# A state-space and a neighbour-sum stage whose outputs, norms and expert preparation are done per group

### What does this kernel compute?

```python
# stage 4: state space, 2048 rows in 16 chunks of 128; D_INNER = 256
Y = (Y_diag + Y_off + xh * D[:, None]).reshape(Bsz, L, D_INNER)
Y = Y * jax.nn.silu(z)
Y = Y * jax.lax.rsqrt(jnp.mean(Y * Y, axis=-1, keepdims=True) + EPS) * norm_w
out = Y @ W_out
return out @ W_lin + b_lin
# stage 5: neighbour mean. h = layernorm(x); x += h @ w_own + bias + (adj @ (h @ w_nb)) / row sums of adj
# stage 6: 8 experts of width 512, the best 2 of a row weighted by softmax
# layernorm: (x - mean) / sqrt(var + 1e-5)
```

### Which lines change?

The state-space groups are unrolled. In group g the outputs of group g-1, their norm statistics and the first step of the next norm are put between the chunks. Square roots and reciprocals of this part become an add and a power of -0.5 on Pool, four columns at a time. The normed rows of stage 5 go into y_rows instead of the ring. The neighbour sums are unrolled too, and between them stand the norm of stage 6, its gate products and the split of hT, each a group or two behind. Pool's split of the expert weights now waits for VectorE's addition of the own part, ahead of the sums.

```diff
+        def norm_pool(pool, n, c):
+            tiles = slice(4 * c, 4 * c + 4)
+            pool.wait_ge(S("mean_var"), NT * n + 4 * (c + 1))
+            pool.tensor_scalar(std[:, tiles], mean_var[:, tiles, 1], EPS, None, ALU.add).then_inc(S("std"), 1)
+            pool.wait_ge(S("std"), NG * n + c + 1)
+            pool.tensor_tensor(rstd[:, tiles], std[:, tiles], power[:, :], ALU.pow).then_inc(S("rstd"), 1)
...
         def norm_vector(dve, n, c):
-            dve.wait_ge(S("std"), NG * n + c + 1)
-            dve.reciprocal(rstd[:, tiles], std[:, tiles]).then_inc(S("rstd"), 1)
+            if n != 4:
+                dve.wait_ge(S("std"), NG * n + c + 1)
+                dve.reciprocal(rstd[:, tiles], std[:, tiles]).then_inc(S("rstd"), 1)
...
         def moe_pool(pool, L, before_x):
             pool.wait_ge(S("x_updates"), before_x)
+            if L == "L2":
+                pool.wait_ge(S("g_own"), NG)
...
         def mamba_groups(eng, body):
-            with eng.Fori(0, NG - 1) as g:
-                body(g, False)
-            body(NG - 1, True)
+            for g in range(NG):
+                body(g, g == NG - 1)
...
         def mamba_scalar(act, n):
                 if not last:
                     tanh(g, 3)
                     rows(g)
+                if g:
+                    norm_scalar(act, n + 1, g - 1)
                 copy_turned(3)
                 tail(3)
-            act.wait_ge(S("m_square"), NT + 2)
-            act.activation(sumsq[:, :], sumsq[:, :], ACT.Sqrt, scale=1.0 / DI, bias=EPS).then_inc(S("m_rms"), 1)
+            norm_scalar(act, n + 1, NG - 1)
...
         def mamba_pool(pool, n):
+                    if i == 1 and g:
+                        roots(g - 1)
+                    if i == 3 and g:
+                        norm_pool(pool, n + 1, g - 1)
+            def roots(g):
+                tiles = slice(4 * g, 4 * g + 4)
+                on_chunk(pool, g, "m_square", 3)
+                pool.tensor_scalar(sumsq[:, tiles], sumsq[:, tiles], 1.0 / DI, EPS, ALU.mult, ALU.add)\
+                    .then_inc(S("m_rms"), 1)
+                pool.wait_ge(S("m_rms"), g + 1)
+                pool.tensor_tensor(sumsq[:, tiles], sumsq[:, tiles], power[:, :], ALU.pow).then_inc(S("m_rms_inv"), 1)
...
         def mamba_vector(dve, n):
+                    if g:
+                        if i == 1:
+                            add_outputs(g - 1)
+                        if i == 2:
+                            norm_stats(dve, n + 1, g - 1)
+                        if i == 3:
+                            norm_vector(dve, n + 1, g - 1)
...
+            add_outputs(NG - 1)
+            norm_stats(dve, n + 1, NG - 1)
+            norm_vector(dve, n + 1, NG - 1)
...
         def sage_tensor(pe, n):
+            for c in range(NG):
+                if c >= 2:
+                    pe.wait_ge(S("hT"), NG * n + c - 1)
+                norm_tensor(pe, n, c, 6 + c % 2)
+                if c:
+                    inputs(c - 1)
...
+                if q == 2 and c >= 1:
+                    if c >= 3:
+                        pe.wait_ge(S("gate_sums"), NG + c - 2)
+                    norm_tensor(pe, n + 1, c - 1, 4 + (c - 1) % 2)
+                if q == 0 and c >= 2:
+                    gates(pe, 1, n + 1, c - 2, 4 + c % 2)
...
         def sage_scalar(act, n):
+            for c in range(NG):
+                norm_turned(act, n, c, 6 + c % 2)
             for c in range(NG):
                 act.wait_ge(S("g_in"), 4 * c + 4)
                 act.copy(four(sage_y[:, 4 * c:4 * c + 4, 0:D]), group_of(c)[:, :, :, 0:D]).then_inc(S("g_y1"), 1)
+            for c in range(NG):
+                norm_std(act, n + 1, c)
+                norm_scalar(act, n + 1, c)
+                norm_turned(act, n + 1, c, 4 + c % 2)
+                hT_high(act, n + 1, c)
...
         def sage_vector(dve, n):
+                if q == 0 and c >= 1:
+                    norm_vector(dve, n + 1, c - 1)
+                if q == 1 and c >= 2:
+                    gate_sums(dve, 1, c - 2, 4 + c % 2)
+                    hT_low(dve, 1, c - 2)
+                if q == 3:
+                    norm_stats(dve, n + 1, c)
```

More of the change, by code:

```diff
@@ L62, in program @@
                   "s_st": ("g_y", 9), "s_stT": ("g_y1", 4), "s_mixed": ("g_rec", 16),
-                  "s_x_bias": ("g_sums", 16), "s_temp": ("g_x_bias", 1), "s_weights": ("g_x", 18),
+                  "s_x_bias": ("g_sums", 16), "s_temp": ("g_x_bias", 1), "s_weights": ("g_x", 16),
                   "logits_loaded": ("gat_loaded", 32), "s_loaded": ("bias_loaded", 16), "m_halved": ("value_w", 2),
@@ L89, in program @@
         shift = sb("shift", [P, NT])
+        power = sb("power", [P, 4])
         gat_pack = sb("gat_pack", [P, 902])
@@ L260, in norm_row @@
         def norm_row(n, i):
+            if n == 4:
+                return y_rows[:, i, :]
             return h_all[:, i, :] if n == 7 else h_ring[:, i % 8, :]
@@ L279, in norm_ring_free @@
         def norm_ring_free(eng, n, c):
-            if c >= 2:
+            if c >= 2 and n != 4:
                 eng.wait_ge(S("h_turned"), NT * n + 4 * (c - 1))
@@ L314, in norm_turned @@
             act.copy(hT[:, c * 512:(c + 1) * 512], ps[:, bank, :]).then_inc(S("hT"), 1)
[L316 to L335, removed]
         def hT_ready(eng, n, c=NG - 1):
@@ L694, in moe_tensor @@
             per = len(items)
-            if L == "L2":
-                for c in range(NG):
-                    gates(pe, m, n, c, c % 2)
             pe.wait_ge(S("gate_sums"), NG * (m + 1))
@@ L770, in moe_scalar @@
             per = len(items)
-            if L == "L2":
-                for c in range(NG):
-                    hT_high(act, n, c)
             act.wait_ge(S("moe_loaded"), 16 * 9)
@@ L821, in moe_vector @@
             m1, m2, k1 = (topm[:, q, :] for q in range(3))
[L822 to L825, removed]
             dve.wait_ge(S("gate_sums"), NG * (m + 1))
@@ L1166, in mamba_scalar, with mamba_pool @@
             mamba_groups(act, body)
-            act.wait_ge(S("m_square"), NT + 2)
-            act.activation(sumsq[:, :], sumsq[:, :], ACT.Sqrt, scale=1.0 / DI, bias=EPS).then_inc(S("m_rms"), 1)
-        def mamba_pool(pool):
+            norm_scalar(act, n + 1, NG - 1)
+        def mamba_pool(pool, n):
             pool.wait_ge(S("m_dA"), 1)
@@ L1203, in body @@
                         tri_times(g, i + 2)
+                    if i == 1 and g:
[9 more added lines that the diff above has]
+                pool.tensor_tensor(sumsq[:, tiles], sumsq[:, tiles], power[:, :], ALU.pow).then_inc(S("m_rms_inv"), 1)
+            pool.memset(power[:, :], -0.5).then_inc(S("power"), 1)
+            pool.wait_ge(S("power"), 1)
             tri_times(0, 0)
@@ L1207, in mamba_pool @@
             mamba_groups(pool, body)
+            roots(NG - 1)
+            norm_pool(pool, n + 1, NG - 1)
         def mamba_vector(dve, n):
@@ L1336, in body, with add_outputs @@
                     mix(g, 4)
-            mamba_groups(dve, body)
[L1339 to L1346, removed]
+            def add_outputs(g):
+                if g == 0:
+                    dve.wait_ge(S("m_x_bias"), 1)
+                dve.wait_ge(S("m_rms_inv"), g + 1)
+                on_chunk(dve, g, "m_y_rows", 3)
+                for i in range(4 * g, 4 * g + 4):
+                    dve.scalar_tensor_tensor(x[:, i, :], y_rows[:, i, :], sumsq[:, i:i + 1], x[:, i, :],
+                                             ALU.mult, ALU.add).then_inc(S("x_updates"), 1)
+            mamba_groups(dve, body)
+            add_outputs(NG - 1)
+            norm_stats(dve, n + 1, NG - 1)
+            norm_vector(dve, n + 1, NG - 1)
         def add_to_rows(pool, n, bias, name, loaded, count):
@@ L1360, in sage_tensor, with inputs @@
             pe.wait_ge(S("sage_loaded"), 16 * 2)
[L1361 to L1364, removed]
+            def inputs(c):
+                hT_ready(pe, n, c)
+                for i in range(4 * c, 4 * c + 4):
+                    pe.matmul(ps[:, i // 2, (i % 2) * 2 * D:(i % 2 + 1) * 2 * D], hT[:, i * P:(i + 1) * P],
+                              sage_w[:, :], start=True, stop=True).then_inc(S("g_in"), 1)
+            for c in range(NG):
[4 more added lines that the diff above has]
+                    inputs(c - 1)
+            hT_ready(pe, n, NG - 1)
+            inputs(NG - 1)
             pe.wait_ge(S("g_y"), 2 * NG + 1)
             pe.wait_ge(S("g_own"), 1)
[L1367 to L1373, removed]
+            for i in range(NT):
+                b, c, q = i % 2, i // 4, i % 4
+                if i >= 2:
+                    pe.wait_ge(S("g_x"), i - 1)
+                for j in range(NT):
+                    mm = pe.matmul(ps[:, b, 0:PW], adjT[:, j, i * P:(i + 1) * P],
+                                   sage_y[:, j, 0:PW], start=(j == 0), stop=(j == NT - 1))
+                mm.then_inc(S("g_sums"), 1)
+                if q == 2 and c >= 1:
[4 more added lines that the diff above has]
```

(39 more changed lines are left out.)

### What does the profiler show before the change?

The page is one execution under the profiler, slowest core; times in us unless marked ns, Lnnn a source line. Parts: engine busy times, 40 slices in busy tenths (PEclk is TensorE's granted clock), DMA queues, the critical chain, the costliest instruction groups (busy, mean ns, idle before and its releaser), DMA issues.

```text
span 1055.9 us, 15985 instructions
## 1 busy us (share of the span) xinstructions
PE 894.3 (85%) x4997; PEld 711.7 (67%) x4997; DVE 789.2 (75%) x1629; ACT 607.0 (57%) x1127; POOL 192.8 (18%) x175
## 2 busy tenths in 40 slices
PE   5997989969977788857968999999889999766568
PEld 4996777769943445434547777777589999622447
DVE  4896998758966786664357999999748899589541
ACT  5795788777654443332034888888686878234120
POOL 2001133100023445401020211121000000056400
PEclk9998999989996887667977999999979999789768
DMA  9910332000000000010001111220000000300001
GB/s 198 212 29 1 116 129 99 1 1 2 2 0 1 1 0 0 1 40 1 0 0 46 61 60 60 100 80 12 1 1 2 2 2 2 136 21 0 1 0 40
DMA packets 29399, 38.37 MB, mean 36 GB/s; under 512 B 4672, under 2 KB 25808, under 8 KB 27280
## 3 DMA queue, kind: packets, MB, share of 16 engines
q1 hardware_dynamic: 21024, 29.28, 8.4%
q0 software_dynamic: 8320, 8.39, 4.8%
HBM read 44.87 MB, written 1.18 MB: 44 GB/s over the span
## 4 chain that ended last, share of the span: by engine, by line
PE 66%; DVE 19%; issue 6%; ACT 4%; DMA 3%; POOL 2%; DVEq 0%; SPq 0%; ACTq 0%; POOLq 0%
PE ps L447 22%; PE ps L703 18%; PE ps L1371 4%; DVE h_parts L865 3%; DVE big L875 2%; DMA adjT<-in_adjT 2%; PE ps L1059 2%; DVE big L1251 2%; PE ps L1571 2%; PE ps L309 1%; DVE stats L269 1%; PE ps L422 1%; PE ps L990 1%; PE ps L385 1%; PE ps L670 1%
## 5 line engine op out<-in xcount | busy, mean ns | idle before, releaser
L447 PE MATMUL ps<-G,big 128*128 128x129 f32 x2048 | 239.9, 279 | 5.9 <-DVE big L572 5.8
L447 PEld LDWEIGHTS ps<-G,big 128*128 128x128 f32 x2048 | 236.4, 195 | 7.1 <-DVE big L572 5.2
L572 DVE SCALAR_TENSOR_TENSOR big<-big,F,adjT 128x512 f32<-128x512 f32 x256 | 184.9, 748 | 35.2 <-PE ps L447 13.8
L703 PE MATMUL ps<-hT_parts,w_parts 128*128 128x512 f32 x576 | 165.8, 399 | 8.1 <-POOL w_parts L897 5.6
L508 ACT ACTIVATE big<-ps,KF 128x512 f32<-128x512 f32 x256 | 159.5, 698 | 22.3 <-DVE big L572 18.7
L703 PE MATMUL ps<-h_parts,w_parts 128*128 128x512 f32 x576 | 163.9, 394 | 6.2 <-DVE h_parts L865 6.2
L865 DVE TENSOR_TENSOR h_parts<-big,h_parts 128x512 fp32r<-128x512 f32 x192 | 150.0, 782 | 1.1
L875 DVE TENSOR_TENSOR big<-big 128x512 f32<-128x512 f32 x192 | 138.0, 722 | 13.3 <-ACT big L790 10.7
L790 ACT ACTIVATE big<-ps,b_T 128x512 f32<-128x512 f32 x192 | 131.2, 687 | 19.1 <-PE ps L703 17.6
L783 ACT CAST h_parts<-big 128x512 fp32r<-128x512 f32 x192 | 118.3, 616 | 34.3 <-DVE big L875 34.0
L703 PEld LDWEIGHTS ps<-hT_parts,w_parts 128*128 128x128 f32 x576 | 110.2, 193 | 35.4 <-issue 6.6
(11 more groups left out here) (296 smaller groups left out, 1209.4 us busy)
## 6 DMA issues: line engine op xcount, KB each, us to landing
big<-comb_L SPq DMA_DIRECT2D x14, 1024.0 KB, 4.8
adjT<-in_adjT POOLq DMA_DIRECT2D x8, 1024.0 KB, 31.3
expert_in<-in_L_ffn_W SPq DMA_DIRECT2D x16, 256.0 KB, 5.1
adjT<-in_L_hyinT SPq DMA_DIRECT2D x1, 2336.0 KB, 10.3
expert_in<-in_L_ffn_W SPq DMA_DIRECT2D x16, 128.0 KB, 4.1
x<-in_x SPq DMA_DIRECT2D x4, 256.0 KB, 4.1
adjT<-in_L_hyoutT SPq DMA_DIRECT2D x1, 1024.0 KB, 6.6
out<-x SPq DMA_DIRECT2D x4, 256.0 KB, 2.3
```

Source lines behind the costliest of these rows:

```text
L447: mm = pe.matmul(ps[:, b0 + i // 2, i % 2 * VC:(i % 2 + 1) * VC], PR[:, j % SLOTS, i * P:(i + 1) * P], G[:, sign, j, :], start=(j == 0 and ...
L572: dve.scalar_tensor_tensor(PR[:, j % SLOTS, :], scaled[:, j % AHEAD, :], F[:, sign, j:j + 1], adjT[:, j, c * 512:(c + 1) * 512], ALU.min i ...
L703: mm = pe.matmul(out, w[p], xs[q], start=flags["first"] and step == 0, stop=flags["first"] and step == 2, skip_group_check=not flags["first"])
```

### How fast was the old version?

| | before |
|---|---|
| median of 3 runs | 1058.81 us (1057.44 to 1059.81) |
| profiled execution | 1057.77 us, span 1055.9 us |
| granted TensorE clock, mean | 0.893 |
| TensorE matmul busy | 894.3 us (85%) |
| VectorE busy | 789.2 us (75%) |
| ScalarE busy | 607.0 us (57%) |
| Pool busy | 192.8 us (18%) |

### What happened to the run time?

Run time went down by 1.1%.

The kernel after takes 1047.58 us (median of 4 runs, 1042.99 to 1051.14); beside it the kernel before took 1059.1 us (4 runs). The ratio is 0.9892, with a 95% interval of 0.9857 to 0.9927, so it is faster by 8 to 15 us. Timed again beside the experiments it took 1047.91 us (4 runs), ratio 0.9900 (0.9882 to 0.9918).

The account below looks back on a forecast made before the run. VectorE was taken to pace the state-space loop, TensorE the neighbour sums, with engines taking turns before and behind the sums. 1058.8 - 6.5 (state-space) - 9.5 (sums) = 1042.8 us, forecast 1043 us, range 1036 to 1050.

Parts of the forecast that it names:

- The state-space half: State-space stage up to the first neighbour sum: 10.5 us saved, 7 us lost, 3 us given back, net 6.5 us saved.
- The sums' half: Neighbour sums and the stretch behind them: sums 4.5 us longer, 14 us less behind them, net 9.5 us saved.
- The weight split: Pool's earlier splitting of the expert weights: falls under the neighbour sums and frees nothing more.
- The way to the first sum: Last chunk to first neighbour sum: first sum 20 us after the last chunk instead of 30, 10.5 us saved.
- The state-space loop: Looped state-space groups: 7 us lost to moved work and Pool waits, 3 us back from constants replacing loop registers.
- The last group: Last state-space group: moved work on VectorE felt only in part, within the 7 us lost.
- The strongest way to the other side: Pool's power steps hold VectorE 5 us a wait, two waits in four groups, ending near 1066 us; slower given 0.03.
- The sum: Whole kernel: 1058.8 - 6.5 - 9.5 = 1042.8 us, forecast as 1043 us; faster by over 0.2% given 0.94.

### Why was the prediction right in its sum and wrong in several steps?

The main cause of the gain is the half of the change at the neighbour sums: the norm of stage 6, its gate products and the splits moved out of the stretch behind the sums. It makes the kernel 10.2 us shorter between the first sum and the ranking, the first step behind the gate products (55.1 us in place of 65.4). Made alone it brought the kernel to 1048.15 us, and the whole change to 1047.91 on the same chip. The state-space half, made alone, changed the time by no more than the runs can tell (ratio 0.9997, 0.9981 to 1.0012).

**The sums' half.** The prediction held that the sums would grow by 4.5 us and the stretch behind them shrink by 14 us, 9.5 us saved. Measured: 3.0 us and 13.2 us, 10.2 us saved. The work between the sums cost less than forecast although it was more: 12 turns (three times 0.44 us) and 16 gate products, not the 8 of the forecast (twice 0.79 us). The clock granted over the sums was 0.96, while in the old place 32 gate products took 6.64 us at 0.50, the lower of the two clock levels (1.2 GHz). The size was right, and so was the mechanism but for the weight split.

**The weight split.** The prediction said that Pool's earlier split of the expert weights frees nothing. This step was wrong. Moved alone it made the kernel before faster (ratio 0.9955, 0.9936 to 0.9974) and took 3.2 us out of the stretch behind the sums. With all of the change but this split the kernel took 1052.1 us where the kernel before took 1058.37, and was 2.2 us longer than the whole change between the first sum and the ranking. Beside Pool's split VectorE's pairs of normed rows took 1.54 and 2.04 us in place of 0.60, and its shifts 0.53 and 0.68 us in place of 0.16; each ended less than 0.1 us behind an instruction of Pool. The prediction looked only at whether anyone waited for the split's result. No one did; the work itself held VectorE up. The sum escaped this error because the 14 us had been read from the trace of before with those 3 us in it. So the half's 10.2 us are about 3.2 us from the split and 7 from the reordering if the split is moved first, and 2.2 and 8 if it is moved last. TensorE's clock alone, raised in the old order by extra products, was worth 2.9 us there; how much of that lies within the gain of the reordering was not separated.

**The way to the first sum.** Between the last gated output of the state-space stage and the first neighbour sum the forecast saved 10.5 us, and 6.7 us came (6.3 to 6.7 in the four traces with this part of the change unaltered). This term was mis-sized. In the kernel before, Pool's bias addition (4.51 us from 479.43) was over at 483.94 us, ahead of VectorE's first cast at 486.25. With the input products moved forward it ran beside the casts, and one cast took 3.15 us where the others take 0.41. With the addition begun earlier (8.5 us into this stretch in place of 16.1) and nothing else changed, the cast took 0.42 us and the way became 2.7 us shorter. The other part lies in the chain from the end of the last square (464.17 us) to the last of the group's normed rows (470.44 us), which took 6.3 us against 4.5 us in the estimate, with Pool's two power steps of 1.0 us each in it. The first of them replaced ScalarE's root and VectorE's reciprocal, which took 1.8 us before, 1.28 us of them the load of ScalarE's table; Pool's step took 1.3 us. The second, the root of the norm, put 1.35 us into the chain. From the end of the last square to the first sum the way was 31.0 us before and 24.1 us after, where the forecast had 30 and 20: the held cast (2.7 us) and the longer chain (1.8 us) cover the 4.1 us above 20, with 0.4 us the other way that were not traced.

By the Trainium skill, "SBUF — State Buffer", section "SBUF: two separate sides", VectorE and GpSimd (here Pool) share one pair of ports to SBUF, held by one of them for a whole instruction while the other fully blocks; its section "Who interferes with whom" has casts and tensor-scalar operations among those that can take it. The trace agrees: the cast that began while Pool's addition ran ended 0.3 us behind the addition's end.

**The state-space loop.** Forecast was 7 us lost to moved work and 3 us given back by constants in place of loop registers, 4 us net. The first three of the four groups grew by 4.5 us, and that this is near the 4 is luck: both terms were wrong. Unrolled and with nothing moved they took 106.2 us in place of 105.5, so nothing is given back. The unrolled kernel as a whole took 1060.28 us against 1058.99 (ratio 0.9993, 0.9957 to 1.0029). The moved work in two groups cost 3.8 us (76.1 us in place of 72.3), 1.9 us a group instead of 2.9.

**The last group.** The prediction gave the last state-space group a part of the 7 us. It took 24.2 us before, and 22.4 or 25.4 us in two traces of one and the same changed kernel. In the ten traces of this case, of which four have this group's old code and one an unrolled form of it, it runs from 21.3 us at a granted 0.77 to 29.2 us at 0.50, in the order of the clock. That is more than the state-space half has to give. It is also a part of why the first trace of the changed kernel (15.1 us less) promised more than the medians (11.5 us less): in that trace the last group was short by 1.8 us and the start early by 0.9 us, which leaves 12.4 us. What sets the clock of this group was not found: it differs between executions of one program, and no run changed it on purpose.

By the Trainium skill, "TensorE: Matmul & The Clock Gate", section "What's actually happening", the number of matmuls that run at the lower clock before it rises differs from run to run of the same kernel. The trace agrees for this stretch in the middle of a kernel: 0.75 and 0.64 granted for the same 82 products in two executions.

**The strongest way to the other side**, waits of 5 us for Pool's power steps in every group, did not come. Inside the loop the power steps took 1.0 us each and no wait of VectorE for them is recorded there. Only behind the last group do they stand in the chain.

**The sum.** The state-space half was forecast at 6.5 us and brings nothing that the timed runs can tell (its trace has 1.9 us without the last group). This more than covers the 4.6 us between 1043 us and the measured 1047.58, and the half at the sums gave 0.7 us more than forecast. The time lies in the range because the half that carries the gain was right.

### What carries over to other kernels?

Work that stands in turns behind a stretch which one engine owns can go into that stretch: here 3.0 us more in the sums bought 13.2 us behind them. Before a piece of Pool's work is called free since nobody waits for it, look at what VectorE does beside it: a VectorE instruction several times as long as its fellows, ending with one of Pool's, is the sign, and both a split and a bias addition could be moved to where VectorE was idle or off the critical path. When one trace shows more than the medians do, cut two traces of the same program at the same events before explaining the surplus.

### What did the runs show of the hardware?

The stretch of short products that alternate with other engines' work followed the granted clock: the last state-space group took 21.3 us at a mean of 0.77 and 29.2 us at 0.50 with the same work in it, while the stretch from the first sum to the ranking, in which TensorE is busy nearly throughout, took 54.9 to 55.2 us in the four traces that have all of this half of the change. Pool's power of -0.5 on 128x4 values took 1.01 to 1.04 us, where an add, or a multiply and an add, with constants on the same shape took 0.19 to 0.31 us. A load of ScalarE's function table took 1.28 us. The start of the state-space stage moved between 329.0 and 333.2 us over the ten traces, with the stages ahead of it unchanged.
